# First and last items of four stages in a new order, and products that nobody reads, in a fused two-layer block

## The chip, the cores and the metric

The kernel runs on one core of one Trainium2 chip, as one launch. The metric is the device time in microseconds, the median of several runs. Before the change it is 1442.57 us (3 runs, 1441.53 to 1442.82).

## The reference

Sixteen sequences (B = 16) of S = 112 rows of C = 256 channels go through two layers in float32:

```python
x = x + L0_xattn(layernorm(x), ctx)        # 16 heads of 16, 375 context rows of 128
x = x + L0_moe(layernorm(x))               # 8 experts 256-512-256, gelu, top 2 by router logits
# L1, with ln = layernorm with gain and bias
y = ln(x'); y = y + mha(y, y, causal)      # a1: 16 heads of 32, then li2/li3 (256-1024-256, gelu)
y = ln(y);  x = x' + y + mha(y, ctx)       # a2: the same with the 375 context rows
logits = x @ Wg                            # 8 experts of L1's last step share f1, f2
x = x + gate(top 2 of softmax(logits)) * (relu(x' @ w1) @ w2)
```

`x'` is the layernorm of the running x. The routed experts of L0 see only the rows sent to them: each row is written to a slot of its expert, and tiles of 128 slots go through the expert's two products.

## The kernel before

Everything of an item (a sequence) stays in SBUF: `X` holds all 16 items. The stages follow one another on every engine's own instruction stream, each a software pipeline written by the helper `pipelined(eng, body, items, ahead, behind)`: the body is called for items -ahead to items + behind - 1, its middle as a hardware loop, and `has(it - 1)`, `is_item(it, n)` and the like pick what is issued in which call. The order within a body is written out by hand, one list per engine (`a0_tensor`, `a0_vector` and so on), and engines meet only at counters (semaphores). PSUM banks 4 to 6 are handed from job to job in a fixed order (`Ring`). So an instruction that waits holds back everything behind it in its engine's list.

- `a0`, cross attention of L0, 16 items. In call -1 it makes item 0's rows, keys, values and queries. Before it SP issues 8 loads (item 0's rows, constants, weights), then in `a0_sync` call -1 the first context and, as one transfer of 1680 KB, `X[:, 1:16]`. VectorE's call 0 begins with the statistics of item 1, which wait for that transfer (`s_x1`). The routing follows two items behind: layernorm `nr` gives `xr`, TensorE transposes it, `logits0`, `pick` (top 2, on VectorE), `rank` (TensorE), `assign_slots` (VectorE, which casts the slots to `idx_b`, L607), `scatter` (POOL, two indirect DMAs of `xs0`, L617). `keep_rows` copies `xr` to `xs0` (L566). There is one `xs0` and one `idx_b`, so both wait for the scatter of the item before (`c_sc(b - 1)`).
- The joint to the MoE. When item 13 has its slots, SP clears the tails of the 8 experts' regions (`zero_tails`, 352 KB each); item 14's scatter waits for them. Behind the tails SP issues 3 MB of weights of `a1`. After item 15's slots VectorE computes which tile belongs to which expert (`route_vector`, 15 steps, ends with `c_idx`). SP waits for item 15's scatter and for `c_idx` and loads the first tile; TensorE waits for `c_idx`.
- MoE, 35 tiles, 5 a call: load (SP, three tiles ahead), transpose, up (L945), gelu, down (L967), bias, store. In call 0 SP issues all 8 broadcast rows and the remaining 1 MB of `a1` weights at one place (`load_a1`).
- `a1`, self attention. POOL gathers both expert rows of an item from DRAM (`gather`, for item 0 and 1 without waiting for a combination), VectorE adds them (`combine`, L1069), then layernorm `nB` (statistics on VectorE, power on POOL, apply on VectorE), gain and bias (`Residual.affine` on POOL, L1089 and L1092, and `bias`, L1099), layernorm `nC`, and TensorE transposes (`u_xtr`, L301). `a1_front_vector` and `a1_front_gpsimd` do this for items 0 and 1, `a1_vector` for the others: in call -1 combine(2) stands first, ahead of item 0's query copies (L1256). On TensorE `u_xtr(1)` is the last of call -1, ahead of item 0's scores (L1137).
- `f2`, a feed forward of 4 groups of 4 items, with the gate behind it: after `add` (X complete for an item) statistics, power, `router_apply` (L293), `transpose_g` (L301), two copies (`copy_g` on ScalarE to `hT`, `copy_g_static` on VectorE to `xTr`, L1874), `logits_g` (L1885), `copy_logits_g` (L1890). There is one `xTr`: `transpose_g(b)` waits for the copy of b - 1, and `copy_g_static(b)` for the logits of b - 1. In the last group TensorE's list is down(12), transpose 11, logits 10; down(13), transpose 12; down(14), logits 11, transpose 13, logits 12; down(15), transpose 14, logits 13; up(0,0), transpose 15, logits 14, up(0,1), logits 15, up(0,2). Each down is 16 products of L1502.

Of the kernel before, what the change touches and what calls it, by code (L numbers as in the profile page):

```python
# [20 lines left out]
P = 128  # L21
# [107 lines left out]
GB = 4  # L129
# [28 lines left out]
def program(nc, t, out):  # L158

    te, ve, ae, ge, se = nc.tensor, nc.vector, nc.scalar, nc.gpsimd, nc.sync  # L160
    with ExitStack() as ctx:
# [60 lines left out]
        s_x1 = Counter(nc, "x1", 1, 16)  # L222
# [10 lines left out]
        def table(func):  # L233

            ae.activation(junk3[:, :], k["eps"][0:1, :], func)

# [317 lines left out]
        idx_b = sb("idx_b", [S, TOP, 1], U32)  # L554
        slots_x, slots_y = t["slots_x"], t["slots_y"]
        (xs0,) = carve(wa1[:, 1536:1792], (S, C))
# [37 lines left out]
        def assign_slots(b, bank):  # L594
# [10 lines left out]
            if c_sc.due(b - 1):  # L605
                ve.wait_ge(*c_sc(b - 1))
            ve.tensor_copy(idx_b[:, :, 0], posk0).then_inc(c_slot.sem, 1)  # L607
            ve.tensor_copy(slot[:, :, bass.ds(b, 1)], posk0.unsqueeze(2)).then_inc(c_slot.sem, 1)

        def scatter(b):  # L610
# [4 lines left out]
            pool_gate()  # L615
            for n in range(TOP):
                ge.indirect_dma_start(slots_x, bass.IndirectOffsetOnAxis(ap=idx_b[:, n, :], axis=0),  # L617
                                      xs0, None).then_inc(c_sc.sem, 16)
# [83 lines left out]
        def a0_vector(it):  # L702
            for g in range(4):
# [3 lines left out]
                if g == 0 and has(it + 1):  # L707
                    if is_first(it + 1):
                        ve.wait_ge(*s_x(0))
                    if is_first(it):  # L710
                        ve.wait_ge(*s_x1(0))
                    n0.statistics(it + 1, X[:, it + 1, :])
# [55 lines left out]
        def a0_sync(it):  # L768
# [4 lines left out]
            if is_first(it + 1):  # L773
                se.dma_start(X[:, 1:B, :], t["x"][1:B, :, :].rearrange("b s c -> s b c")).then_inc(s_x1.sem, 16)
# [206 lines left out]
        def load_a1():  # L981
            dma = lambda dst, src, c_: se.dma_start(dst, src).then_inc(c_.sem, 16)
            se.wait_ge(*c_routed(0))
            for n, name in enumerate(ROWS):
                dma(rows[name], t["rows"][n, :].partition_broadcast(S), s_rows)
            for n, dst in (("wk", wk1), ("wv", wv1)):
                dma(dst, t["a1_" + n].rearrange("(n p) m -> p n m", p=P), s_wa1)
# [6 lines left out]
        def moe_sync(it):  # L994
            for u in range(R):
# [3 lines left out]
                if is_first(it) and u == 1:  # L999
# [1176 lines left out]
```

## Time and profile before

| what | value |
|---|---|
| median of 3 runs | 1442.57 us |
| profiled execution, its own time | 1441.28 us |
| its span, first to last instruction | 1439.4 us |
| TensorE, VectorE, ScalarE, POOL busy | 93%, 61%, 51%, 27% of the span |
| mean granted TensorE clock | 0.974 of full |
| chain that ended last | PE 66%, issue 12%, DVE 9%, POOL 8%, ACT 2%, DMA 2% |
| a tile's load, issue to landing (median) | 2.0 us |
| two 1024 KB loads of `a1` weights, issue to landing (median) | 9.4 us |
| `X[:, 1:16]`, 1680 KB, issue to landing | 11.4 us |

The profile is one execution. Its own time is 1.3 us below the median and 1.9 us above its span. PE is TensorE's products, PEld its weight loads, DVE VectorE, ACT ScalarE, SP the engine that issues the loads, SPq its queue. A line such as L301 or L1069 can be a helper's and stand for many places; the text says which item it is. Last MoE product: it ends at 502.1 us.

### The profile page before, as it was taken

Reading aid. Unit: us, or ns where it says so; the run is one execution under the profiler, and the core shown is the slowest. Engines: PE = TensorE matmul, PEld = TensorE weight load, DVE = VectorE, ACT = ScalarE, POOL = GpSimd, SP = SyncE. Lnnn points to the kernel's source line nnn. Section 1 sums busy time; section 2 is a strip of 40 time slices with the busy share of each in tenths; the row PEclk is TensorE's granted clock in tenths of the full one; section 3 lists DMA queues with packets and bytes.
Section 4 is the critical chain, followed back from the end, with each engine's and each line's share of the span. In section 5 each row is a group of like instructions: output and inputs, shape, how many; then the busy total and the mean of one; then the engine's idle time right before and its main releaser. Section 6 shows DMA issues by size and latency. Waiting matters only on the chain.

```text
span 1439.4 us, 37957 instructions
## 1 busy us (share of the span) xinstructions
PE 1342.1 (93%) x11646; PEld 1015.9 (71%) x11647; DVE 871.4 (61%) x2366; ACT 728.1 (51%) x2348; POOL 389.6 (27%) x913
## 2 busy tenths in 40 slices
PE   6999999996899949999999989999999999998998
PEld 4776676774799837777767667777777776676666
DVE  5889998886332237777730148888888884123200
ACT  3666666663334316777651236766666665111211
POOL 0122221222000067777420113343343432001000
PEclk9999999996899969999999999999999999999999
DMA  4111111135322110000400000000000000000000
GB/s 108 42 54 33 53 49 49 46 109 182 121 70 69 57 34 15 19 19 19 161 1 6 0 12 12 7 11 5 11 11 5 11 1 1 1 1 1 13 13 26
DMA packets 42411, 52.45 MB, mean 36 GB/s; under 512 B 4664, under 2 KB 35112, under 8 KB 42216
## 3 DMA queue, kind: packets, MB, share of 16 engines
q1 hardware_dynamic: 39272, 44.25, 9.9%
q0 software_dynamic: 3072, 7.34, 1.7%
q8 instruction: 38, 0.62, 0.2%
q14 instruction: 29, 0.24, 0.1%
HBM read 37.69 MB, written 13.89 MB: 36 GB/s over the span
## 4 chain that ended last, share of the span: by engine, by line
PE 66%; issue 12%; DVE 9%; POOL 8%; ACT 2%; DMA 2%; SPq 1%; DVEq 0%; POOLq 0%; ACTq 0%
PE psum L1502 11%; PE psum L1481 9%; PE psum L389 9%; PE psum L358 6%; PE psum L436 5%; PE psum L945 4%; PE psum L967 4%; PE psum L417 4%; PE psum L448 4%; PE psum L430 3%; DVE nmax L365 2%; DVE work L404 2%; PE psum L301 2%; PE psum L1269 2%; ACT work L1152 2%
## 5 line engine op out<-in xcount | busy, mean ns | idle before, releaser
L374 ACT ACTIVATE wa<-psum,nmax 112x375 f32<-112x375 f32 x512 | 286.5, 574 | 127.1 <-DVE nmax L365 125.5
L365 DVE TENSOR_REDUCE nmax<-psum 112x2 f32<-112x750 f32 x256 | 229.7, 934 | 43.7 <-PE psum L358 40.9
L389 PE MATMUL psum<-const,wa 112*125 112x112 f32 x1536 | 239.7, 283 | 5.3 <-DVE work L404 3.1
L389 PEld LDWEIGHTS psum<-const,wa 112*125 112x125 f32 x1536 | 204.1, 190 | 41.7 <-issue 17.9
L404 DVE COPY work<-psum 125x448 f32<-125x448 f32 x256 | 156.8, 614 | 9.0 <-PE psum L389 9.0
L358 PE MATMUL psum<-work 32*112 32x375 f32 x1024 | 120.4, 523 | 6.0 <-issue 3.6
L417 PEld LDWEIGHTS psum<-work 125*32 125x32 f32 x3072 | 71.4, 110 | 69.5 <-issue 42.6
L1502 PE MATMUL psum<-arena 128*112 128x256 f32 x512 | 115.1, 384 | 0.8 <-ACT arena L1491 0.6
L1502 PEld LDWEIGHTS psum<-arena 128*112 128x112 f32 x512 | 91.0, 179 | 23.3 <-issue 2.3
L1493 ACT ACTIVATE arena<-psum,cols 128x448 f32<-128x448 f32 x64 | 40.0, 634 | 130.1 <-PE psum L1502 86.6
L374 ACT ACTIVATION_READ_ACCUMULATOR wa<-psum,nmax (+1 forms) x512 | 105.0, 205 | 0.0
L417 PE MATMUL psum<-work 125*32 125x112 f32 x3072 | 102.3, 266 | 0.8 <-issue 0.7
L1481 PE MATMUL psum<-arena 128*128 128x448 f32 (+1 forms) x256 | 101.3, 545 | 0.0
L1152 ACT ACTIVATE work<-psum,nmax 112x112 f32<-112x112 f32 x256 | 86.4, 390 | 21.4 <-DVE nmax L1143 21.4
L402 ACT ACTIVATE work<-psum 125x448 f32<-125x448 f32 x128 | 70.0, 547 | 41.4 <-PE psum L389 40.1
L231 POOL TENSOR_TENSOR junk<-const 1x1 f32<-1x1 f32 x270 | 50.7, 188 | 130.4 <-DVE rsum L456 40.3
L443 ACT ACTIVATE work<-psum 128x375 f32<-128x375 f32 x96 | 46.4, 483 | 65.7 <-PE psum L436 64.0
L301 PE MATMUL psum<-const,work 112*128 112x112 f32 x288 | 49.9, 274 | 30.6 <-DVE work L293 18.0
L1481 PEld LDWEIGHTS psum<-arena 128*128 128x128 f32 x256 | 47.9, 192 | 40.8 <-issue 39.8
L1114 ACT ACTIVATE work<-psum,cols 128x112 f32<-128x112 f32 (+1 forms) x112 | 46.4, 476 | 53.8 <-PE psum L301 40.1
L1241 PE MATMUL psum<-work,wa 128*128 128x112 f32 x512 | 68.6, 285 | 1.8 <-ACT work L1114 1.5
L945 PE MATMUL psum<-work,arena 128*128 128x128 f32 x560 | 69.5, 278 | 0.0
(227 smaller groups left out, 2431.3 us busy)
## 6 DMA issues: line engine op xcount, KB each, us to landing
work<-slots_x SPq DMA_DIRECT2D x35, 128.0 KB, 2.0
slots_y<-work SPq DMA_DIRECT2D x35, 128.0 KB, 1.7
arena<-in_w1e SPq DMA_DIRECT2D x16, 256.0 KB, 2.8
arena<-in_w2e SPq DMA_DIRECT2D x16, 256.0 KB, 3.2
work<-in_ctxT SPq DMA_DIRECT2D x16, 187.5 KB, 2.4
work<-in_ctx SPq DMA_DIRECT2D x16, 187.5 KB
slots_x<-arena SPq DMA_DIRECT2D x8, 352.0 KB
wa<-in_a_li SPq DMA_DIRECT2D x2, 1024.0 KB, 9.4
```

Source lines behind the costliest of these rows:

```text
L301: ins = te.transpose(bank[:, cb * rows_:(cb + 1) * rows_], src[:, cb * P:(cb + 1) * P], ident[0:rows_, 0:rows_])
L358: ins = te.matmul(psS[0:S, r, 0:L], self.Q[32 * r:32 * r + 32, way * self.chunks + c, :], self.KT[32 * r:32 * r + 32, c, :], start=True, s ...
L365: ve.tensor_reduce(nmax[:, 2 * p:2 * p + 2], psS[0:S, r:r + 2, 0:L], AX.X, ALU.max, negate=True).then_inc(self.mx.sem, 1)
L374: ae.activation(self.Pr[:, 2 * (p % 4) + i, :], psS[0:S, r, 0:L], ACT.Exp, bias=nmax[:, 2 * p + i:2 * p + i + 1], accum_out=sums[:, bass.d ...
L389: ins = te.transpose(bank[0:LK, i * S:(i + 1) * S], self.Pr[:, 4 * (g % 2) + r, kb * LK:(kb + 1) * LK], ident[0:S, 0:S])
L404: ve.tensor_copy(dst, of).then_inc(self.ptv.sem, 1)
L417: ins = te.matmul(psO[32 * r:32 * r + 32, c * S:(c + 1) * S], self.V[:, way * self.chunks + c, kb, 32 * r:32 * r + 32], self.PT[:, g % 2, ...
L436: te.matmul(bank[:, 0:L], self.wk[:, 0, c * P:(c + 1) * P], self.ctxT, start=True, stop=True)\
L945: ins = te.matmul(psH[:, r, fb * P:(fb + 1) * P], w1r[:, r, cb, fb * P:(fb + 1) * P], xgT[:, r, cb, :], start=cb == 0, stop=cb == CB - 1)
L1152: ae.activation(Pr1[:, r, c_, :], psS[0:S, r, c_ * S:(c_ + 1) * S], ACT.Exp, bias=nmax[:, 4 * r + c_:4 * r + c_ + 1], accum_out=sums[:, ba ...
L1481: ins = te.matmul(psS[:, f % 4, 0:GS], self.w1[:, cb, XH(f)], hT[:, cb, bass.ds(g * GS, GS)], start=cb == 0, stop=cb == CB - 1)
L1502: ins = te.matmul(psT[0:S, q % 2, 0:C], hid[:, f, q * S:(q + 1) * S], self.w2[:, f, :], start=f == 0, stop=f == FB - 1)
```

## The change

Four joints are edited, and 96 products are added.

1. Start. `X[:, 1]` becomes a transfer of its own ahead of `a0_sync`; `X[:, 2:]` follows behind the first context (`s_x2`, waited for in call 1). VectorE makes item 0's statistics between its two large memsets, before the constants are in. ScalarE loads the table of Exp as soon as the constants are in.
2. Joint to the MoE. Item 15 uses `xsz` and `idx_z`, and its copy and cast no longer wait for item 14's scatter. The 3 MB behind the tails move into the MoE: `load_a1(step)` issues two transfers at a tile, for 7 tiles.
3. Joint to `a1`. VectorE does gain and bias of items 0 and 1 (`scale`), gather(2) comes before POOL's `bias` of both, combine(2) and its statistics go behind the query copies of call -1, and `u_xtr(1)` with its copy goes behind item 0's scores.
4. Gate. `router_apply(q)` comes right behind `router_statistics(q)` in the last group; the copies of the other items move one place.
5. `keep_awake(n, bank)` issues n products identity by identity, 128 x 128, into a bank that nobody reads then: 8 before `a0`, 8 ahead of the router's last transposition, 8 behind the last router logits, 10 behind the last ranks, 6 when `c_idx` is there, 56 ahead of `a1`.

```diff
+        def keep_awake(n, bank):
+            for _ in range(n):
+                te.matmul(psum[:, bank, 0:P], ident, ident, start=True, stop=True)
...
         def keep_rows(b):
             ge.wait_ge(*nr.c_xh(b))
-            if c_sc.due(b - 1):
+            if c_sc.due(b - 1) and not is_item(b, B - 1):
                 ge.wait_ge(*c_sc(b - 1))
             pool_gate()
-            ge.tensor_copy(xs0, xr).then_inc(c_xs.sem, 1)
+            ge.tensor_copy(xsz if is_item(b, B - 1) else xs0, xr).then_inc(c_xs.sem, 1)
...
+                if g == 0 and is_item(it, B + 1):
+                    keep_awake(8, 0)
...
+                if g == 3 and is_item(it, B):
+                    keep_awake(8, 0)
...
-                se.dma_start(X[:, 1:B, :], ...).then_inc(s_x1.sem, 16)
+                se.dma_start(X[:, 2:B, :], ...).then_inc(s_x2.sem, 16)
...
+        def load_a1(step):
+            if step == 0:
+                se.wait_ge(*c_routed(0))
+            for n in (2 * step, 2 * step + 1):
+                if n < len(ROWS):
+                    se.dma_start(rows[ROWS[n]], t["rows"][n, :].partition_broadcast(S)).then_inc(s_rows.sem, 16)
+                else:
+                    name, dst = (("wq", wq1), ("wk", wk1), ("wv", wv1), ("li1", a1_li1), ("li2", a1_li2),
+                                 ("li3", a1_li3))[n - len(ROWS)]
...
-                if is_first(it) and u == 1:
-                    load_a1()
+                if isinstance(it, int) and 0 <= it * R + u - 1 < 7:
+                    load_a1(it * R + u - 1)
...
+            def scale(self, eng, b):
+                if is_first(b):
+                    eng.wait_ge(*s_rows(0))
+                eng.wait_ge(*self.norm.c_xh(b))
+                if self.xa.due(b - 1):
+                    eng.wait_ge(*self.xa(b - 1, 2))
+                eng.tensor_tensor(self.xs, self.xb, rows[self.ln + "_g"], ALU.mult).then_inc(self.xa.sem, 1)
+                eng.wait_ge(*self.xa(b, 1))
+                eng.tensor_tensor(XA[:, b, :], self.xs, rows[self.ln + "_b"], ALU.add).then_inc(self.xa.sem, 1)
...
             combine(0)
             rows1_statistics(0)
+            rows1_apply(0)
+            r1.scale(ve, 0)
             combine(1)
-            rows1_apply(0)
             rows1_again(0)
             rows1_statistics(1)
             rows1_apply_again(0)
             rows1_apply(1)
+            r1.scale(ve, 1)
...
             nB.power(0)
-            r1.affine(0)
             nC.power(0)
             nB.power(1)
+            ge.wait_ge(*c_cmb(1))
+            gather(2)
             r1.bias(0)
-            r1.affine(1)
-            gather(2)
+            r1.bias(1)
...
-            if ready1(it + 3, 2):
+            if ready1(it + 3, 3):
                 combine(it + 3)
...
+            if is_item(it, -1):
+                combine(2)
+                rows1_statistics(2)
...
-                    if f == 2 * q + 3 and has(g - 1, GROUPS):
+                    if f == min(2 * q + 3, FB) and has(g - 1, GROUPS):
                         copy_g_static((g - 1) * GB + q)
-                    if f == min(2 * q + 5, FB + 2) and has(g - 1, GROUPS):
+                    if f == (2 * q + 5 if q < 2 else 2 * q + 4) and has(g - 1, GROUPS):
                         copy_logits_g((g - 1) * GB + q)
+                if last and f > FB:
+                    copy_g_static(g * GB + f - FB - 1)
                 if last and f > FB + 1:
-                    copy_g_static(g * GB + f - FB - 2)
-                if last and f > FB + 2:
-                    copy_logits_g(g * GB + f - FB - 3)
+                    copy_logits_g(g * GB + f - FB - 2)
+                if last and f >= FB:
+                    router_apply(g * GB + f - FB)
...
                 eng.wait_ge(*s_const(0))
+                keep_awake(8, 0)
                 pipelined(eng, a0_tensor, B, ahead=1, behind=2)
+                eng.wait_ge(*c_pick(B - 1, 10))
+                keep_awake(10, 0)
                 eng.wait_ge(c_idx.sem, 1)
+                keep_awake(6, 0)
                 pipelined(eng, moe_tensor, TILES // R, ahead=1, behind=1)
                 eng.wait_ge(*s_wa1(0))
+                keep_awake(56, 5)
```

## Rows read from the trace of the kernel before

**Rows 1.** Windows of 4 us: PE, PEld, DVE, ACT, POOL busy, clock, DMA share, GB/s

```profile
340.00:344.00 4.00, 3.20 (x32) 2.29 (x32) 2.02 (x9) 0.90 (x2) 1.01 (x4) 0.50 0.63 213
508.00:512.00 4.00, 0.00 (x0) 0.00 (x0) 1.57 (x6) 0.00 (x0) 2.90 (x6) 0.50 0.28 86
1324.00:1328.00 4.00, 4.00 (x14) 3.03 (x14) 0.00 (x0) 0.00 (x0) 0.00 (x0) 0.71 0.00 0
```

**Rows 2.** Timeline, first 32 us: start, us, engine, line, what, [idle before <-releaser]

```profile
8.42 1.28 ACT L500 ACT_TABLE_LOAD   x1 [8.29 <-PE psum L301]
...
10.12 1.62 PE L436 MATMUL psum<-work,first 128*128 128x375 f32 x2 [1.79 <-ACT work L500]
...
19.28 2.71 PE L358 MATMUL psum<-work 32*112 32x375 f32 x8 [2.44 <-ACT wa L374]
...
16.51 0.42 DVE L260 BATCH_NORM_STATS2 n_stat<-X 112x6 f32<-112x256 f32 x1 [2.23 <-issue]
...
17.07 1.75 DVE L365 TENSOR_REDUCE nmax<-psum 112x2 f32<-112x750 f32 x2
...
20.92 0.94 DVE L365 TENSOR_REDUCE nmax<-psum 112x2 f32<-112x750 f32 x1 [1.48 <-PE psum L358]
...
27.09 1.78 DVE L365 TENSOR_REDUCE nmax<-psum 112x2 f32<-112x750 f32 x2 [1.21 <-PE psum L358]
...
31.75 1.78 DVE L365 TENSOR_REDUCE nmax<-psum 112x2 f32<-112x750 f32 x2 [1.81 <-PE psum L358]
```

**Rows 3.** The first context load: issue duration (ns) and start, us to landing

```profile
L772 SPq DMA_DIRECT2D work<-in_ctxT x1: 467/467/467, 4.6 to 4.6; - x1
...
DMA to landing us min/median/max: 4.5/4.5/4.5
```

**Rows 4.** Chain of waits, 320 to 400 us: start, us, what

```profile
352.05 6.05 DMA slots_x<-wa,idx_b
...
360.86 2.54 DMA slots_x<-wa,idx_b
...
368.31 2.95 PE psum L945 x16
...
371.48 1.79 PE psum L945 x16
```

**Rows 5.** Timeline of DVE and PE before the first tile

```profile
358.19 0.17 DVE L607 CAST idx_b<-LG 112x2 uint32<-112x2 f32 x1 [2.81 <-DMA slots_x<-wa,idx_b]
...
366.42 0.66 PE L920 MATMUL psum<-const,work 128*128 128x128 f32 x2 [11.87 <-DMA work<-slots_x]
```

**Rows 6.** Waits of TensorE, 340 to 374 us: in total, times, longest

```profile
PE psum L591 <- DVE LG L586: 2.5, 1, 2.5
PE psum L301 <- DVE LG L600: 2.4, 1, 2.4
```

**Rows 7.** Timeline of PE, POOL and DVE at the start of self attention

```profile
517.59 0.60 PE L301 MATMUL psum<-const,work 112*128 112x112 f32 x2 [15.46 <-DVE work L293]
...
533.59 0.61 PE L301 MATMUL psum<-const,work 112*128 112x112 f32 x2 [1.30 <-DVE work L293]
...
521.89 0.18 POOL L1055 COPY idx_b<-idx 112x2 uint32<-112x2 uint32 x1
...
526.52 1.01 DVE L1069 SCALAR_TENSOR_TENSOR X<-work,p,X 112x256 f32<-112x256 f32 x2 [7.41 <-DMA work<-slots_y,idx_b]
...
533.36 1.34 DVE L1069 SCALAR_TENSOR_TENSOR X<-work,p,X 112x256 f32<-112x256 f32 x2
536.04 2.09 DVE L1143 TENSOR_REDUCE nmax<-psum 112x8 f32<-112x896 f32 x2 [1.35 <-PE psum L1137]
```

**Rows 8.** Waits of TensorE, 1150 to 1345 us

```profile
PE psum L301 <- DVE wa L1874: 5.2, 3, 1.8
```

**Rows 9.** Timeline of PE at the end of the gate logits

```profile
1317.06 3.62 PE L1502 MATMUL psum<-arena 128*112 128x256 f32 x16
...
1323.18 5.25 PE L1502 MATMUL psum<-arena 128*112 128x256 f32 x16
```

More of the change, by code:

```diff
@@ L604, in assign_slots @@
             step(4, ve.tensor_reduce(posk0, prod0, AX.X, ALU.add))
-            if c_sc.due(b - 1):
+            if c_sc.due(b - 1) and not is_item(b, B - 1):
                 ve.wait_ge(*c_sc(b - 1))
-            ve.tensor_copy(idx_b[:, :, 0], posk0).then_inc(c_slot.sem, 1)
+            ve.tensor_copy((idx_z if is_item(b, B - 1) else idx_b)[:, :, 0], posk0).then_inc(c_slot.sem, 1)
             ve.tensor_copy(slot[:, :, bass.ds(b, 1)], posk0.unsqueeze(2)).then_inc(c_slot.sem, 1)
@@ L615, in scatter @@
             pool_gate()
+            idx, rows_x = (idx_z, xsz) if is_item(b, B - 1) else (idx_b, xs0)
             for n in range(TOP):
-                ge.indirect_dma_start(slots_x, bass.IndirectOffsetOnAxis(ap=idx_b[:, n, :], axis=0),
-                                      xs0, None).then_inc(c_sc.sem, 16)
+                ge.indirect_dma_start(slots_x, bass.IndirectOffsetOnAxis(ap=idx[:, n, :], axis=0),
+                                      rows_x, None).then_inc(c_sc.sem, 16)
         def transpose_router(b, bank):
@@ L707, in a0_vector @@
                 if g == 0 and has(it + 1):
-                    if is_first(it + 1):
-                        ve.wait_ge(*s_x(0))
                     if is_first(it):
                         ve.wait_ge(*s_x1(0))
-                    n0.statistics(it + 1, X[:, it + 1, :])
+                    if is_item(it, 1):
+                        ve.wait_ge(*s_x2(0))
+                    if not is_first(it + 1):
+                        n0.statistics(it + 1, X[:, it + 1, :])
                 if has(it):
@@ L979, in m_store @@
             se.dma_start(slots_y[bass.ds(j * P, P), :], yg[:, r, :]).then_inc(m_st[r].sem, 16)
[L981 to L987, printed above, removed]
+        def load_a1(step):
[7 more added lines that the diff above has]
+                                 ("li3", a1_li3))[n - len(ROWS)]
+                    se.dma_start(dst, t["a1_" + name].rearrange("(n p) m -> p n m", p=P)).then_inc(s_wa1.sem, 16)
         def tile_of(it, u, lag):
@@ L1092, in affine @@
                 ge.tensor_tensor(XA[:, b, :], self.xs, rows[self.ln + "_b"], ALU.add).then_inc(self.xa.sem, 1)
-                if not (self.pre == "a1" and is_first(b)):
-                    self.bias(b)
+                self.bias(b)
+            def scale(self, eng, b):
[7 more added lines that the diff above has]
+                eng.tensor_tensor(XA[:, b, :], self.xs, rows[self.ln + "_b"], ALU.add).then_inc(self.xa.sem, 1)
             def bias(self, b):
@@ L1318, in a1_tensor @@
                 u_scores(it)
+            if is_first(it):
+                u_xtr(1, ring1.place("x", 1))
             if has(it - 1):
@@ L1343, in a1_tensor @@
                 u_vproj(it + 1, ring1.place("v", it + 1))
-            if has(it + 2):
+            if has(it + 2) and not is_item(it, -1):
                 u_xtr(it + 2, ring1.place("x", it + 2))
@@ L1349, in a1_scalar @@
                 u_vcopy(it, ring1.bank("v"))
+                if is_first(it):
+                    u_xcopy(1, ring1.bank("x"))
                 for r in range(4):
@@ L1362, in a1_scalar @@
             early_act1(it, B - 1, 2)
-            if has(it + 2):
+            if has(it + 2) and not is_item(it, -1):
                 u_xcopy(it + 2, ring1.bank("x"))
@@ L1964, in f2_vector @@
                     f_2.add(g, f - FB)
-                    if last and f > FB:
-                        router_apply(g * GB + f - FB - 1)
                     if last:
@@ L2069, in _ @@
                 zero_tails(eng)
-                eng.wait_ge(*x0.tr(B - 1))
-                for n, dst in (("wq", wq1), ("li1", a1_li1), ("li2", a1_li2), ("li3", a1_li3)):
-                    dma(dst, blocks(t["a1_" + n]), s_wa1)
                 eng.wait_ge(*c_sc(B - 1))
@@ L2099, in _ @@
                 eng.wait_ge(*s_const(0))
+                table(ACT.Exp)
                 pipelined(eng, a0_scalar, B, ahead=1, behind=2)
@@ L2113, in _ @@
             def _(eng):
+                ve.memset(x0.V, 0.0).then_inc(c_vz.sem, 1)
+                ve.wait_ge(*s_x(0))
+                n0.statistics(0, X[:, 0, :])
                 ve.memset(zeros, 0.0).then_inc(c_zero.sem, 1)
-                ve.memset(x0.V, 0.0).then_inc(c_vz.sem, 1)
                 eng.wait_ge(*s_const(0))
```

16 lines of the change are left out of this document (6 added, 10 removed).

## Prediction

> **What bounds the kernel now.** I read the page first: TensorE is busy 93% of the span and 66% of the chain is its. So the long middles of the stages (MoE tiles, self attention, cross attention, feed forward) leave little, and what the change touches are the four joints between them. I then asked for the joints in windows of 4 us, and the timelines of all engines and the chain in them. In the windows the reader is to see TensorE empty or half empty, and its clock at the lower level, 1.2 GHz (0.50), before the MoE and before self attention, and in part at the end of the gate logits [rows 1]. The four joints:
>
> - Start. After its first 8 scores TensorE stands 2.44 us. VectorE is the cause: its statistics of item 1 wait 2.23 us for the one transfer that brings X[1] to X[15], and item 0's row maxima are queued behind them [rows 2].
> - Attention to MoE. Item 15 may not be scattered until item 14's scatter has landed, and that took 6.05 us from its second issue, while item 15's took 2.54 us [rows 4]. VectorE waits 2.81 us for the same landing, and TensorE is without work for 11.87 us [rows 5].
> - MoE to self attention. TensorE is idle 15.46 us. Then it stands twice more: for a query copy that VectorE has queued behind combine(2) (which itself waits 7.41 us for its gather), and for the transposition of item 1, which stands ahead of item 0's scores [rows 7].
> - End of the gate. Three pauses in the last group, together 5.2 us, the longest 1.8: a transposition waits for a VectorE copy that is queued behind the sum of the block just made [rows 8].
>
> **Start.** Table load: the 1.28 us of the load stand today between the first transposition and its copy [rows 2]; issued when the constants land, at about 4.5 us, it is hidden under the weights' transfer (transposition at 7.7). The copy could then let the keys start at 8.8 instead of 10.12 us. But the keys need item 0's context, issued at 4.6 and landed 4.5 us later, 9.1 us [rows 3]. X[1] alone now stands ahead of it: one issue of some 0.45 us. Keys at 9.55, so 0.55 us gained. The second part: statistics(1) find X[1] landed and run before the first scores are done. The row maxima, at 17.07 today, follow the scores, which would stand at 14.5 and give the first pair at 15.2: 1.9 us earlier in all, the 0.55 included. That is the term. X[2:] has until iteration 1, some 15 us later. The 8 products after the constants (1.5 us at the slow rate, below) end at 6.0, before 7.7. Clock: it fell in the pause before 19.28 and the next row maxima came 6.17 us after the pair at 20.92, later ones 4.66 us apart (the three last of [rows 2]); 1.5 us hang on that. The pause shrinks from 2.44 to some 1.1 us. I take half, 0.75. Sum 2.65; ends 0.5 (context later than thought, clock falls) and 3.4.
>
> **Price of a product nobody reads.** Sixteen products of 128x128 with their weight loads took 2.95 us at the low clock and 1.79 at the high one (the two last of [rows 4]): 0.18 and 0.11 us each. Those of the change have that shape. The 8 before the router's last transposition (1.5 us), the 8 after the last logits and the 10 and 6 around the routing stand in pauses of 2.4, 2.5 and 11.9 us [rows 6]: they cost nothing, and each microsecond by which such a run outlasts its pause is a microsecond lost. The 56 start at 502.1 and need 6.3 to 10.3 us of a pause of 15.46 [rows 7]: nothing, down to a price of 0.26 us each. As the clock came down about 5 us after TensorE stopped at 502.1 (508 to 512 is all at 0.50, [rows 1]), products that end at 508.5 leave it low again before the next real work; I give them no gain either. An upper bound for one is the 128x375 product at the start, 0.81 us at the low rate [rows 2].
>
> **Attention to MoE.** Rows and indices of item 15 get buffers of their own, so neither POOL's copy nor VectorE's cast waits. VectorE goes on 2.8 us earlier, and the index chain behind it ends 2.8 us earlier. The scatter: item 14's starts where it did (its indices come at 349.7, the tails landed at 349.9; without the 3 MB of weights of the queue that stood behind the tails the landing is sooner, and the indices bind). Item 15's follows at 356.3 instead of 359.6 and with 2.5 us of landing is done at 360.1, the indices at 360.5. So both limits move together, the first tile's load follows, and TensorE begins at 363.5 instead of 366.42: 2.9 us. Ends: 2.0 and 4.2. The 3 MB, and 1 MB more, move into MoE iterations 0 and 1, two transfers a tile. What is queued behind them on SP is the tiles' loads. These are issued three tiles ahead (3.7 us each), so a landing of some 5 us instead of 2.0 is covered. I cost it at 0; by the 9.4 us that a pair of 1 MB transfers needs it could be 2 us.
>
> Within this stretch TensorE was busy 3.20 of 4 us at 340 to 344, mostly with transpositions, and its clock stayed at 0.50 [rows 1]. The Trainium skill (TensorE: Matmul & The Clock Gate, Part 4, PE-mode transpose) says that transpositions do not count as work for the clock; the trace agrees with that here. By it the products, which are no transpositions, could bring the clock back where the same time of transpositions did not: that is rival 1.
>
> **MoE to self attention.** VectorE now does item 0's and 1's scaling itself. apply(0) comes before combine(1) (512.2 instead of 513.2), two additions of about 0.45 us, combine(1), and then statistics and apply again: item 0's transposition starts at some 516.8 instead of 517.59. Little, because combine(1) still stands between. More comes behind. gather(2) no longer stands behind five POOL additions: it starts at 517.35 instead of 521.76, its index copy following at 521.89 [rows 7]. combine(2) no longer blocks the query copies: it stands behind them. A hidden wait is added: VectorE's second addition of item 1 wants a count that includes bias(0), which POOL has behind gather(2): free at 521.35 only. Then 0.4 for the addition, 0.65 for statistics, 2 x 0.36 for query copies: combine(2) at 523.4 instead of 526.52, 3.1 us earlier. From there gather(3), two powers and the second apply follow as before, item 1's transposition came 7.07 us after combine(2) and the end of combine(3) 8.18 us after it (533.36 + 1.34). But item 0's scores no longer wait for that transposition; by 527.6 they are done. So the row maxima start when combine(3) ends, 523.4 + 8.2 = 531.6, instead of 536.04: 4.4 us [rows 7]. All of self attention follows from there at its own pace. Ends: 2.5 (POOL late) and 6.
>
> **End of the gate.** The order on TensorE is unchanged, VectorE's is new: apply(q) right behind statistics(q). First pause (1.84 us): copy(11) and apply(12) are done under the next block, 1.9 us gained. Second: the copy of item 12 now waits for the logits of 11, which TensorE makes only after block 14. VectorE stands at it with apply(13), the sum of block 14 and the copy of logits 11 queued behind, and TensorE pauses twice (0.9 and 0.9 us) instead of once: block 15 starts 2.65 us after block 14 ended instead of 2.5, a loss of 0.15. Third: nothing is late, item 14's transposition follows at once; item 15's stands behind one up product and waits 0.3 for its apply; the second up starts 3.1 us after block 15 instead of 4.6: 1.5 gained. Clock: block 15 took 5.25 us instead of 3.62, 1.65 us more, after the two first pauses [rows 9]. The first pause is gone, the second is in two parts. I take half, 0.8. Sum 4.05, ends 1.5 and 5. The reordering in groups 1 and 2 is nothing: TensorE waits nowhere there.
>
> **Sum.** 2.65 + 2.9 + 4.4 + 4.05 = 14.0 us. The profiled execution took 1441.28 (span 1439.4), so 1427.3; the median of the runs shown is 1.3 above it, so 1428.5.
>
> **Rivals.**
> 1. The products do hold or bring back the clock at all joints: routing 0.9 us sooner, both halves left out above (1.5), warm queries before self attention 1 us: about 1425. For it: the share of true products rises; against: the 56 end 8 us early. By the skill's sentence on transpositions it would come out so.
> 2. The second waits take more: VectorE's wait for bias(0) and POOL's queue eat most of the third term (2 left), the second gate pause brings the clock down, and the weights in MoE delay one tile by 2 us: 14.0 - 2.4 - 0.8 - 2.0 = 8.8 gained, 1433.7. For it: POOL has three more things between gather(2) and gather(3). Against: each cover is 2 us or more.
> 3. Slower: a product on one PSUM region that is overwritten each time does not run at the rate of [rows 4] but at that of an isolated one. It decides at the 56. Above 0.26 us each the first transposition is late; up to 0.41 VectorE still ends last; above about 0.6 the whole gain of the other joints is gone. At 0.81 the 56 take 45 us, 22.5 beyond the cover: with the 9.6 of the other joints 1455. Against: nothing reads or waits between them, and sixteen accumulating ones ran at 0.11.
> 4. Nothing moves: the pauses are filled by later waits, under 3 us gained.
>
> **Chances.** Forecast 0.62 (1425.5 to 1431.5), rival 1 0.10, rival 2 0.20, rival 3 0.03, rival 4 0.05. A measurement of this kernel can tell about 0.2%, 2.9 us, from no change. Faster 0.92, same 0.05, slower 0.03. Range 1424 to 1435: it takes rival 2 in and leaves out the last two and the tails.
>
> **What would show it.** Start: no VectorE wait before statistics(1), row maxima at about 15.2. MoE: TensorE's first transposition near 360.8 (2.65 us of the start off), no wait of 2.8 us at L607, and no wait for a tile's load at tiles 8 to 12. Self attention: first row maxima 29.5 us after the last MoE product instead of 33.9. Gate: two pauses of 0.9 us after block 14 and none after 13 and 15. It is wrong if a run of products lasts beyond its pause, if VectorE's wait for bias(0) shows as the last one before the exponentials, or if the MoE tiles show pauses.

## The result

The changed kernel took 1431.58 us, median of 4 runs (1425.31 to 1432.08), beside 1442.05 for the kernel before (4 runs, 1440.46 to 1442.82): ratio on record 0.9919, 95% interval 0.989 to 0.9948 (the two medians as they stand give 0.9927). So it is faster by 10.5 us; predicted were 14.0 us, 1428.5 in a range of 1424 to 1435. Its profiled execution took 1425.31 (span 1423.5), the lowest of the four. A second series on another chip gave 1431.62 beside 1445.6 (below).

Where the profiled 15.97 us come from (1441.28 against 1425.31): gain in each stretch, from rows of both traces.

| stretch | predicted | profiled |
|---|---|---|
| start: to item 1's first row maxima (36.88 → 29.97), and 1.07 more by item 13's ranking | 2.65 | 7.98 |
| from there to TensorE's third up product of the MoE (373.52 → 361.16) | 2.9 | 4.4 |
| MoE, third up product to last bias addition (128.77 → 135.14) | 0 | -6.4 |
| self attention (to its last row maximum, 226.38 → 222.46) | 4.4 | 3.9 |
| second attention, not edited (a low clock at 1200 to 1208 before, none after) | 0 | 1.4 |
| end of the gate (to the gating) | 4.05 | 4.6 |

### The profile page after: what moved, and what is told of

Its sections match the earlier page's. It is cut to its first block, busy times and chain, and to the rows that moved or that the text cites. A ratio compares the mean times of both kernels' runs of the same rounds, so it can differ in the third digit from the quotient of the medians.

```text
span 1423.5 us, 38338 instructions
## 1 busy us (share of the span) xinstructions
PE 1357.9 (95%) x11838; PEld 1035.5 (73%) x11839; DVE 871.4 (61%) x2370; ACT 727.3 (51%) x2349; POOL 385.5 (27%) x907
## 4 chain that ended last, share of the span: by engine, by line
PE 61%; issue 17%; DVE 10%; POOL 8%; ACT 2%; DMA 1%; DVEq 1%; SPq 0%; POOLq 0%; ACTq 0%
PE psum L394 9%; PE psum L1535 8%; PE psum L1514 7%; PE psum L363 6%; PE psum L441 5%; PE psum L957 4%; PE psum L422 4%; PE psum L979 4%; PE psum L453 4%; DVE nmax L370 3%; PE psum L435 3%; DVE work L409 2%; PE psum L1293 2%; PE psum L306 2%; POOL work L1075 2%
## 5 line engine op out<-in xcount | busy, mean ns | idle before, releaser
L979 PE MATMUL psum<-arena,work 128*128 x280 | 67.5, 384 | 1.7 <-DVE work L987 1.7
```

The costliest lines, as they stand in the source:

```text
L979: ins = te.matmul(psY[:, 0:C], hT_[:, r, fb, :], w2e[:, e, fb, :], start=fb == 0, stop=fb == n - 1)
```

## The profile after

**Start.** TensorE from 4 to 17 us and the first row maxima, changed kernel (start, us, engine, line, what, [idle before <-releaser]); answers to [rows 2]:

```profile
4.42 3.60 PE L240 MATMUL psum<-const 128*128 128x128 f32 x16 [4.42 <-DMA cols<-in_cols]
7.86 0.36 PE L306 MATMUL psum<-const,work 112*128 112x112 f32 x2
9.15 0.87 PE L441 MATMUL psum<-work,first 128*128 128x375 f32 x2 [0.94 <-DMA work<-in_ctxT]
...
14.86 0.89 PE L363 MATMUL psum<-work 32*112 32x375 f32 x4 [1.65 <-ACT wa L379]
15.97 0.89 PE L363 MATMUL psum<-work 32*112 32x375 f32 x4 [0.22 <-ACT wa L379]
```

```profile
11.49 0.42 DVE L265 BATCH_NORM_STATS2 n_stat<-X 112x6 f32<-112x256 f32 x1
...
12.62 1.78 DVE L370 TENSOR_REDUCE nmax<-psum 112x2 f32<-112x750 f32 x2 [0.48 <-PE psum L363]
...
29.97 1.78 DVE L370 TENSOR_REDUCE nmax<-psum 112x2 f32<-112x750 f32 x2 [0.79 <-PE psum L363]
```

VectorE's wait for X is gone. The first row is the 8 products: each is two MATMUL instructions, so x16. The first keys take 0.87 us where they took 1.62: the products brought the high rate to the very first keys, which the prediction did not count.

**Attention to MoE.** TensorE, changed kernel, products (L240) and the router's own work; answers to [rows 5, 6]:

```profile
338.57 3.76 PE L240 MATMUL psum<-const 128*128 128x128 f32 x16
342.12 0.40 PE L306 MATMUL psum<-const,wa 112*128 112x112 f32 x2
343.06 0.53 PE L546 MATMUL psum<-rw,wa 128*112 128x8 f32 x4 [0.54 <-ACT wa L541]
343.44 2.03 PE L240 MATMUL psum<-const 128*128 128x128 f32 x16
346.31 0.33 PE L597 MATMUL psum<-LG,const 112*112 112x8 f32 x2 [0.83 <-DVE LG L592]
346.69 2.48 PE L240 MATMUL psum<-const 128*128 128x128 f32 x20
352.52 2.93 PE L240 MATMUL psum<-const 128*128 128x128 f32 x12 [3.35 <-DVE junk L855]
356.68 0.44 PE L932 MATMUL psum<-const,work 128*128 128x128 f32 x2 [0.61 <-DMA work<-slots_x]
```

VectorE's cast of item 15's indices no longer waits (347.70 0.17 us, no idle time before it; 2.81 in [rows 5]).

**MoE.** SP's issues, VectorE's and the one wait of TensorE, and then the chain's piece under it, changed kernel:

```profile
374.44 0.44 SPq L1003 DMA_DIRECT2D wa<-in_a_wq  x1
374.92 0.47 SPq L1003 DMA_DIRECT2D wa<-in_a_wk  x1
...
378.15 0.46 SPq L1003 DMA_DIRECT2D wa<-in_a_wv  x1
...
378.65 0.47 SPq L1003 DMA_DIRECT2D wa<-in_a_li  x1
...
381.89 0.97 SPq L1003 DMA_DIRECT2D wa<-in_a_li  x2
...
385.24 0.36 SPq L925 DMA_DIRECT2D work<-slots_x  x1
...
394.27 0.68 PE L932 MATMUL psum<-const,work 128*128 128x128 f32 x2 [3.30 <-DMA work<-slots_x]
```

```profile
385.24 8.91 DMA work<-slots_x
```

Windows of 4 us there (PE, PEld, DVE, ACT, POOL busy, clock, DMA share, GB/s), first of the changed kernel, then of the one with spread weights:

```profile
380.00:384.00 4.00, 4.00 (x30) 3.75 (x30) 1.38 (x3) 1.76 (x6) 0.00 (x0) 1.00 0.96 316
384.00:388.00 4.00, 4.00 (x31) 3.74 (x30) 1.22 (x3) 1.67 (x6) 0.00 (x0) 1.00 0.98 351
...
392.00:396.00 4.00, 1.73 (x8) 1.73 (x9) 0.69 (x1) 0.38 (x1) 0.00 (x0) 0.68 0.27 83
396.00:400.00 4.00, 4.00 (x17) 3.64 (x16) 0.00 (x0) 1.14 (x4) 0.00 (x0) 0.50 0.00 0
```

```profile
380.00:384.00 4.00, 4.00 (x31) 3.75 (x30) 1.18 (x3) 1.52 (x5) 0.00 (x0) 1.00 0.84 266
384.00:388.00 4.00, 4.00 (x30) 3.72 (x29) 1.12 (x2) 1.52 (x5) 0.00 (x0) 1.00 0.76 248
```

Four MB of weights go out in 8.4 us and the transfers run full (0.96, 0.98). The tile's load issued behind the last 2 MB lands 8.91 us later, TensorE waits 3.30 us, and behind the wait its clock is at the lower level (0.50 from 396 to 400). The Trainium skill (DMA: Bandwidth & Descriptors, Queues, rings and completion order) says that on each engine the descriptors of a queue are consumed in the order of its ring; a small load behind 2 MB of the same queue then lands after they have gone. The trace agrees: the DMA share is 1.00 in the microsecond before 391 us and 0.38 in the one behind it, and the load lands at 394.15. The same bytes on another engine's queue were not tried, so the order of the queue and the load on the DMA engines are not told apart.

**Self attention.** VectorE's second addition of item 1, TensorE's 56 products, item 1's transposition, first row maxima, changed kernel; answers to [rows 7]:

```profile
515.22 0.43 DVE L1118 TENSOR_TENSOR arena<-work,first 112x256 f32<-112x256 f32 x1 [3.10 <-POOL arena L1123]
...
524.77 2.08 DVE L1167 TENSOR_REDUCE nmax<-psum 112x8 f32<-112x896 f32 x2
```

```profile
495.98 12.67 PE L240 MATMUL psum<-const 128*128 128x128 f32 x112
510.51 0.41 PE L306 MATMUL psum<-const,work 112*128 112x112 f32 x2 [1.86 <-DVE work L298]
...
523.74 0.60 PE L306 MATMUL psum<-const,work 112*128 112x112 f32 x2 [3.12 <-DVE work L298]
```

**Gate.** Last blocks, first of the changed kernel, then of a second execution of it (below, after_again); answer to [rows 8, 9]:

```profile
1308.52 0.41 PE L306 MATMUL psum<-const,wa 112*128 112x112 f32 x2 [0.90 <-DVE wa L298]
1309.68 0.53 PE L1918 MATMUL psum<-wg,wa 128*112 128x8 f32 x4 [0.75 <-DVE LG L1923]
1310.07 3.69 PE L1535 MATMUL psum<-arena 128*112 128x256 f32 x16
```

```profile
1311.88 0.41 PE L306 MATMUL psum<-const,wa 112*128 112x112 f32 x2 [0.90 <-DVE wa L298]
1313.03 0.89 PE L1918 MATMUL psum<-wg,wa 128*112 128x8 f32 x4 [0.75 <-DVE LG L1923]
1313.77 6.65 PE L1535 MATMUL psum<-arena 128*112 128x256 f32 x16
```

The pauses are the same to 0.01 us. Block 15 behind them took 3.69 us once and 6.65 the other time.

## The experiments

Theory: four independent gains by order, one loss by the weights' place, and a clock that after each short pause of TensorE either falls or does not. Rivals: the products make the gain; or it is the clock alone. Three of the four joints have a run with their order alone; the joint to the MoE has none and is read from the stretches.

**after_again**: the changed kernel once more, no edit.

> The changed kernel once more, for the spread of its own runs. Its four runs stood at 1425.3 and three times at 1431 to 1432, with a mean clock of 0.988 and 0.982 to 0.983. Theory: the difference is stretches at the low clock that one execution has and another has not (14 us more of them at half speed are about 6 us), at places such as the tile stall in the MoE (6.4 us in the profile) and the start; then the runs fall again into groups some 6 us apart and follow the clock. Rival: the first run was an outlier of the chip; then all runs stand within 1.5 us of 1431.5.

Measured: 1431.62 us (1427.81 to 1432.15), ratio 0.9905 (0.9883 to 0.9927). Its profiled execution took 1431.98, 6.7 us above the first profile, of which the start has 3.5, the gate 3.3. The expectation was a miss in form: the six times fall into no groups and do not follow the mean clock (1431.98 and 1431.26 us at 0.986 and 0.987, 1429.38 at 0.984).

**no_products**: all 96 products out (8 and 8, 8, 10, 6 and 56 of them).

```
 def keep_awake(n, bank):
-    for _ in range(n):
+    for _ in range(0):
```

> The changed kernel with all 96 idle products left out. Theory: the reordering alone gives the start only the 1.9 to 3.4 us that were forecast (first row maxima at about 15 us, clock low until then), so about 3.5 to 5 us of the 6.9 come back there; the router's end loses its high clock but is rid of 1.4 us of delay (about 0), first MoE tile cold again (1.2 us). Sum 4 to 6 us slower than the changed kernel. Rival: the products are idle decoration, the clock comes up anyway: within 1 us of the changed kernel.

Measured: 1429.98 (1427.87 to 1434.89), ratio 0.9901 (0.9879 to 0.9923). The 4 to 6 us slower that were expected did not come: taken together the products are worth nothing that can be measured. In the stretches below some single ones do go with shorter times. The two first profiles are a poor pair for that: this kernel's was its slowest execution (1434.89), the changed kernel's its fastest.

**spread_weights**: eight pieces of 512 KB, one with one row load a tile, in place of two transfers a tile.

```
-            for n in (2 * step, 2 * step + 1):
-                ...
-                    se.dma_start(dst, t["a1_" + name]...)
+            se.dma_start(rows[ROWS[step]], ...)
+            name, dst, lo, hi = (("wq", wq1, 0, 2), ..., ("li3", a1_li3, 4, 8))[step]
+            se.dma_start(dst[:, lo:hi, :], ...[:, lo:hi, :])
```

> The changed kernel, with the 4 MB of weights as eight pieces of 512 KB, one piece and one row a tile for eight tiles, instead of 1, 1 and 2 MB at three tiles. Theory: the wait of 3.3 us for a tile's load and the low clock behind it (3.1 us) come from 2 MB standing ahead of that load in SP's queue; spread, no tile waits: 6.4 us faster than the changed kernel where that has the stall, first row maxima of self attention 28.6 us after the last MoE product as before. Rival: the stall has another cause (the stores of tiles, or the broadcast rows); then it stays and the time is the same.

Measured: 1425.04 (1421.42 to 1426.98), ratio 0.9872 (0.985 to 0.9893). No wait for a tile; third up product to last bias addition 128.78 us, as before the change (128.77). By the medians it is 6.6 us below after_again, and their ranges do not overlap. So the loss of the MoE is shown: it comes from the weights being issued in a bunch ahead of a tile's load. The rival's rows are not its cause: in the changed kernel the last of them was issued by 371.7, 13 us ahead of the late load.

**no_router_products**: 8, 8, 10 and 6 about the router out; 8 at the start and 56 stay.

```
-                if g == 3 and is_item(it, B):
-                    keep_awake(8, 0)
... (and the three others)
```

> The changed kernel without the 8, 8, 10 and 6 products between the last attention scores and the first MoE tile; 8 and 56 stay. Theory: the 8 ahead of the router's last transposition took 3.76 us instead of 1.5 and held it up by 1.4 us, but the high clock that follows gives back 0.5 in the ranks and logits and 1.8 at the first tiles: without them 0.5 to 1.5 us slower than the changed kernel, and the first up product of the MoE starts on the low clock. Rival: the delay outweighs the clock: 1 us faster.

Measured: 1427.52 (1423.33 to 1431.07), ratio 0.9887 (0.9863 to 0.991); expected was 0.5 to 1.5 us slower than the changed kernel, and it came 4.1 faster than after_again by the medians. Its tile wait was 1.39 us instead of 3.30 (2.19 in after_again), so a part of the difference is the MoE's, not the router's.

**start_reorder**: the kernel before with X[1] by itself, the statistics and the table load early, no products.

```
+        dma(X[:, 1:2, :], ..., s_x1)
...
+        table(ACT.Exp)
```

> The kernel before with the start of the change and no products: X[1] loaded by itself, statistics of item 0 and 1 ahead of the row maxima, the scalar engine's table load first. Theory A (the order of the loads and statistics gives some 1.5 us; the rest of what the changed kernel gained at the start came from the products' effect on the clock): first row maximum at 15.0 to 15.8 us, row maximum of item 1 at 35 to 36 (36.88 before, 29.97 and 33.52 in two runs of the changed kernel, 35.44 in it without products), time 1.5 us under before. Rival B (the order alone gives all): item 1 at 30 to 33.5, time 4 to 7 us under before.

Measured: 1440.8 against 1442.92 (12 and 35 runs), ratio 0.998 (0.9965 to 0.9996). First row maxima at 15.73, item 1's at 35.88: theory A. The order alone is worth 1.0 us up to there in its trace, and 1.1 more from there to item 13's ranking (292.24 us instead of 293.33); by the medians 2.1.

**start_products**: the kernel before and one line more.

```
                 eng.wait_ge(*s_const(0))
+                keep_awake(8, 0)
                 pipelined(eng, a0_tensor
```

> The kernel before with one line more: 8 products nobody reads, once the constants have landed. Theory A (they bring TensorE to the high clock at 9 us and it then keeps its rate, while the pause for X[1:] at 16.8 stays): keys and queries some 1 to 1.5 us sooner, so the pause before the statistics grows by as much and item 1's row maximum is at 35.5 to 37, time within 1 us of before. Rival B (the clock is what the start lacks, whatever the order): no low clock from 16 to 36 us, item 1 at 31 to 34, time 3 to 5 us under before. Rival C (they end after the first transposition could start and delay it): first row maximum later than 17.07.

Measured: 1443.79, ratio 0.9999 (0.9986 to 1.0013); item 1 at 36.48. Keys at the high rate (0.90), but then a pause of 4.72 us ahead of the scores at 19.07 and the low rate behind it. Neither half gives alone what both give in most profiles: A, and not B or C.

**a1_reorder**: the kernel before with the self-attention joint, no products.

```
 # a1_tensor, a1_scalar, a1_front_vector, a1_front_gpsimd, a1_vector, affine: as changed
 # and no keep_awake(56, 5)
```

> The kernel before with the self-attention joint of the change (VectorE scales items 0 and 1 itself, combine(2) behind the query copies, item 0's scores ahead of item 1's transposition) and without the 56 products. Theory A: from the last MoE bias add to the first row maximum of self attention 28.6 us instead of 33.75, to the last one 223.2 instead of 226.38, so 3.1 us under before in time. Rival B (the products ahead of it made it): 31 us or more to the first, and under 1 us gained. Rival C (nothing of it is given back in the items behind): 5 us under before.

Measured: 1437.82, ratio 0.9971 (0.9955 to 0.9986). From the last bias addition 28.62 us to the first row maximum, 222.97 to the last: 5.1 us gained, 3.4 kept. Theory A by the trace; by the medians it is 5.1 us faster, as rival C has it, and the interval (2.0 to 6.5 us) holds both.

**gate_only**: the kernel before with the change's f2_vector alone.

```
-        # f2_vector of the kernel before
+        # f2_vector as changed: apply(q) behind statistics(q)
```

> The kernel before with the change's order on VectorE in the last stage alone. Theory A: no pause of TensorE after blocks 13 and 15, two of 0.7 to 0.9 after block 14, and the stretch from the last row maximum of self attention to the gating 605.0 us where block 15 runs at the low clock and 601.9 where it doesn't (606.51 before; all else of the stretch taken as before): 1.5 to 4.6 us under before. Rival B (the order gives nothing, the 4.6 us of the changed kernel's profile were the clock): within 0.5 us of before.

Measured: 1437.43, ratio 0.9967 (0.9953 to 0.998). To the gating 600.47 us: 6.0 less, 1.4 of them the low stretch at 1200 that this execution lacks too. Theory A; 5.5 us by the medians, and 4.6 in the stretch that was edited.

**spread_8_56** and **spread_8**: spread_weights without the router's 32 products, and then without the 56 too (edits as above).

> The changed kernel with the weights of self attention spread over 8 MoE tiles and without the 32 products about the router; the 8 at the start and the 56 ahead of self attention stay. Theory A (the long landing of a tile and the router's products are two separate costs, 6.4 us in the profiled execution of the changed kernel and 1 to 2 us): no wait for a tile's load in the MoE, 18 to 21 us under before, ratio 0.986. Rival B (the products about the router bring something once the weights are out of the way): ratio at or above the 0.9872 of the kernel with the spread weights alone.

> The same without the 56 products. Theory A (they keep the first items of self attention at the high clock, by the stretch from the last MoE bias add to the last row maximum of self attention: 222.5 us with them against 223.2 without, so some 0.7 us): ratio 0.0005 above that kernel's, stretch 223.0 to 223.6. Rival B (they are for nothing): same stretch within 0.2 us. Rival C (the queries behind them start late for them): the stretch is shorter without.

Measured: 1428.91 (1422.36 to 1430.54), ratio 0.9889 (0.9863 to 0.9914), and 1426.29 (1421.77 to 1427.81), ratio 0.9868 (0.9841 to 0.9895). The tile wait is gone in both. The first was expected at 0.986 and came at 0.9889, but its interval holds the 0.9872 of spread_weights, so A and B are not told apart by the times. Self attention took 222.59 us with the 56 and 223.36 without: A by the trace. The ratio was expected 0.0005 higher without them and came 0.0021 lower, within the intervals, so the times do not show that they help. No run has the spread weights and no product at all.

**spread_pauses**: 6 products more at the start (one group too late, where TensorE has work), 4 and 3 in the gate's two pauses.

```
+                if g == 2 and is_first(it):
+                    keep_awake(6, 7)
...
+                if last and q == 2:
+                    keep_awake(4, 3)     # ahead of transpose_g; 3 more ahead of logits_g
```

> The first of these three kernels with products also inside two short pauses: 6 in the 1.65 us ahead of the third pair of scores at the start, 4 and 3 in the two of 0.9 and 0.75 us behind block 14 of the gate. Theory A (a pause there decides in each execution whether the clock falls behind it; at 0.22 us a product fills the pause and keeps it up): no low clock from 16 to 28 us nor under block 15, so row maximum of item 1 at 29.5 to 31 and block 15 in 3.7 us in every profile, and times 1 to 3 us lower with a smaller spread. Rival B (the products are no help to the clock, or outlast the pause): low clock there as often, or each pause longer than before; time the same or 1 us more.

Measured: 1427.43 (1423.95 to 1430.54), ratio 0.9876 (0.9849 to 0.9903). The start was a miss: item 1 at 36.91, 1.5 us of it the misplaced products (1.53 us at 24.72), the rest the low rate behind a pause of 1.95 us for the context. In the gate the products fit their pauses and block 15 took 3.69 us, but so it did in five of the eight profiles that have this order and no product there:

```profile
1312.17 1.14 PE L240 MATMUL psum<-const 128*128 128x128 f32 x8
1313.22 0.41 PE L306 MATMUL psum<-const,wa 112*128 112x112 f32 x2
1313.46 0.85 PE L240 MATMUL psum<-const 128*128 128x128 f32 x6
1314.37 0.53 PE L1915 MATMUL psum<-wg,wa 128*112 128x8 f32 x4
1314.76 3.69 PE L1532 MATMUL psum<-arena 128*112 128x256 f32 x16
```

**hold_clock**: spread_8_56 with 4 products ahead of the first keys, 6 ahead of the third pair of scores, 4 and 3 in the gate.

```
+                if g == 1 and is_first(it):
+                    keep_awake(6, 7)
...
+                if g == 2 and is_first(it + 1):
+                    keep_awake(4, 3)
```

> The kernel with spread weights and the 8 and 56 products, with further ones in four short pauses: 4 between the first transposition and the first keys (a pause of 0.94 to 1.95 us for the context in the profiles so far), 6 in the 1.65 us ahead of the third pair of scores (the kernel spread_pauses had its 6 one group too late, where no pause is, so they cost it 1.5 us), and 4 and 3 in the two pauses behind block 14. Theory A (TensorE keeps the high rate where the pauses are filled, not by luck): keys at 0.9 us a pair, no low clock from 12 to 28 us, row maximum of item 1 at 29.5 to 31, block 15 in 3.7 us; ratio 0.985 or 0.986. Rival B (the rate at the start falls all the same, or the products stand in the way): row maximum of item 1 at 32 or later, ratio as that of the kernel without them, 0.9889, or above.

Measured: 1424.49 us (1424.12 to 1425.92, 5 runs) beside 1443.49, ratio 0.9866 (0.9848 to 0.9884). TensorE, start:

```profile
8.44 1.91 PE L240 MATMUL psum<-const 128*128 128x128 f32 x8
11.87 0.87 PE L441 MATMUL psum<-work,first 128*128 128x375 f32 x2 [1.52 <-DMA work<-in_ctxT]
...
15.77 1.52 PE L240 MATMUL psum<-const 128*128 128x128 f32 x12
17.58 0.89 PE L363 MATMUL psum<-work 32*112 32x375 f32 x4 [0.30 <-ACT wa L379]
```

Item 1's row maxima came at 32.69, as rival B has it, but because the context landed at 11.87; from the first keys they took 20.82 us, as in the best profile, and the five times lie within 1.8 us where the other kernels with the new start spread over 4 to 8. That is what A says of the clock, but not proof of it: without such products the new start ran as well in three of nine profiles and the gate in five of eight, so the three filled stretches of these two kernels alone could be chance, and the case for A rests on the narrow spread of one series of five. The ratio is as A has it, yet cannot be told from that of spread_8 or spread_weights. It is the version to keep: no slower than any, and in its one series the steadiest. Why the context landed that late was not looked into.

**All profiles by stretch**, us (each is one execution; "order" is the change's order):

| stretch | kernels and times |
|---|---|
| first keys to item 1's row maxima | before's start 26.76, 26.75, 25.82; order 25.70, 26.22; products alone 26.23; order and 8 products 20.82, 20.81, 20.82, 22.31, 22.35, 23.49, 26.51; pauses filled 20.82 |
| item 1 to third up product | before's joint 336.64, 336.01, 336.73, 336.64, 338.26; order 332.6, 332.55, 332.2, 332.4, 332.3, 332.2; with the router's 32 331.2, 332.2, 331.5 |
| third up product to last bias addition | weights ahead of the MoE 128.77, 129.08, 129.88, 129.19, 128.77; two a tile 135.14, 132.86, 132.80, 130.43; spread 128.78, 128.77, 128.78, 128.81, 128.81 |
| to self attention's last row maximum | before's joint 226.38, 227.20, 228.30, 225.93; order 222.97, 223.24, 223.36; with the 56 222.46, 221.97, 222.56, 222.88, 222.59, 222.93, 222.99 |
| last gate group, first block's addition to gating | before's order 24.20, 24.21, 24.30, 22.52; the change's 19.57 (5 times), 21.26 (twice), 22.90; pauses filled 19.56, 19.57 |

## Why the prediction was right, and where it was not

The mechanism of the likeliest case held: four joints, each gaining by order. The number owes part to luck. In the profile the start gave 5.3 us more than said and the MoE took 6.4 that were costed at 0, two errors of opposite sign; and the median, 1431.58, lies at the edge of the forecast's own 1425.5 to 1431.5, nearer to rival 2's 1433.7 than to 1428.5. Two of the signs named beforehand for being wrong came: a run of products outlasted its pause (the 8 in the router), and a MoE tile waits.

- **Start**, mis-sized. The order's part was right: without products the first row maxima come at 15.46 and 15.73 (15.2 said). The step that failed is "ends at 6.0, before 7.7" and no more of the 8 products: with them the keys and queries run at the high rate, and where the clock then holds through the pause of 1.65 us, item 1 comes 4.9 to 5.4 us sooner behind the first keys than by order alone. I had put half of 1.5 us on the clock.
- **Price of a product**, mis-sized by two. x16 in [rows 4] are eight products, since a product of fp32 stands as two instructions. They cost 0.45 us at the low and 0.226 at the high clock (3.60/8 and 12.67/56), not 0.18 and 0.11. (The 2.95 us of [rows 4] are no pure low rate either: the clock rose within them.) The Trainium skill (FP8 and Floating Point Precision, TensorE Precision Notes) has true FP32 as four passes through the array; the measured 0.226 us agrees with that: 4 x 128 columns at 2.4 GHz are, as an estimate from the page, 0.213. In the router the 8 products end at 342.33 and the transposition behind them starts 1.4 us after VectorE had its rows ready (340.75); the 56 took 12.67 us, twice the least that was said, from 495.98 to 508.65. That 508.5 was forecast is a coincidence, as they start 6 us sooner than in that sum. They still end 1.86 us ahead of the next transposition, but only because they ran high: at 0.226 they lie under the 0.26 from which rival 3 decides, at 0.45 they would not.
- **Attention to MoE**, right by its mechanism: by order alone 4.0 to 4.4 us against 2.9. Of these, 1.1 to 1.4 come by item 13's ranking and belong to the start's order, since start_reorder with the old joint has 1.1 too. What is left is 2.8 to 3.3 us, 2.75 of it in VectorE's path from item 14's indices to item 15's (8.65 us before, 5.90 in no_products). From the first up product to the third it took 5.41 us before and 5.2 to 6.3 in the profiles with the new order and no products here, so the first tiles gain nothing.
- **The weights in the MoE**, the step that failed in its mechanism: "a landing of some 5 us instead of 2.0 is covered. I cost it at 0". It was 8.9 us; from its issue to the start of TensorE's wait (390.97) were 5.7 us, so 5 would have been covered. The wait of 3.30 us then brings the clock down, which makes it 6.4. The row that should have warned was in the text: 9.4 us for a pair of 1 MB transfers, from which I took 2 us at most. The price differs between executions: 6.4, 4.1, 4.0 and 1.7 us.
- **Self attention**, right: 28.6 us from the last product to the row maxima (29.5 said), VectorE's wait for bias(0) there with 3.10 us. Of the 5.3 us gained up to there 3.9 are left at the last row maxima (5.1 and 3.4 in a1_reorder). Two intervals give it back. That from item 0's maxima to item 1's is 13.42 us instead of 12.30, and over all fourteen profiles it goes with the clock and not with the order: 12.3 us where 1.8 of them are at the lower level, 12.8 to 12.9 where 3.4 are, 13.1 where 4.5 are, 13.4 where 5.2 are, and 14.0 to 14.2 where 6.6 to 7.1 are, start_reorder and start_products with the old order among these. That from item 2's to item 3's is 13.28 to 13.45 us with the new order and 13.04 to 13.08 with the old: 0.2 to 0.4 us, cause not tried.
- **Gate**, right in the order (no pause after blocks 13 and 15, 0.90 and 0.75 after 14), wrong in form: I took half of the clock's 1.65 us, while of the eight profiles with this order and no products in the pauses five lose nothing, two 1.7 us and one 3.3.
- **Rivals.** Rival 1 (products hold the clock everywhere) is right for the first keys and for the router: behind the 8 products there the last logits take 0.53 us, without them 0.88. The window at 340 to 344 of [rows 1] had not shown as much as I read from it, since of its 3.2 busy us 1.8 were transpositions and 1.35 products. It is not right before self attention, where the window at 524 to 528 of the changed kernel is at 0.50 with them too and the first row maxima come no sooner (28.4 to 29.3 us behind the last addition with the 56, 28.6 without). Rival 2's delayed tile came, with three times its price in the first profile and 0.9 to 2 times in the others; the other half of it did not. Rivals 3 and 4 fell.

The medians stand 6 us above the first profile: the same code at the start took 29.97 or 33.52 us to item 1, and 19.57 or 22.90 in the gate. A stretch that nobody edited varies likewise: from self attention's last row maxima to the last gate group it took 580.9, 582.3 to 582.5 or 583.4 us in the fourteen profiles, so the 1.4 us of the second attention in the first table are luck. The Trainium skill (TensorE: Matmul & The Clock Gate, Part 1) says that how many products run cold differs from run to run of one kernel; the two traces of one code agree.

## What to carry to other kernels

Before large transfers are moved into a stage with small loads on the same queue, add up the bytes ahead of the next small load at the measured rate, and spread them evenly. Size a product that nobody reads by its own instructions and put it only into a pause it fits: in one series of five runs that went with steadier times, and where the work is not waiting its length is added (1.5 us at the start of spread_pauses). A gain that sits behind a short pause is read from several profiles, since one profile shows one side of the clock.

## What was not expected of the hardware

A pause of TensorE of 1.65 us, the same in every execution, had the high rate behind it throughout in three profiles of the new start (scores of 0.89 us for 4 instructions), lost it 2 us later in two (the values' products at 1.51 and 1.24 us instead of 0.83), and at once in four (2.70 or 2.71 us for 8 instructions). The column of the granted clock reads 1.00 at 8 to 12 us in the kernel without products, though its keys there take 1.59 us and not 0.87: so early in the span the durations tell the rate, not the column. And the landing of the first context, asked for at the same place, let the keys start at 9.15 to 11.87 us in the ten profiles in which it was what they waited for.
